# Taking x-1 and the away matrix off GpSimd, and a repeated step in a new order, in a two-layer graph kernel

**Profile.** The page is one execution under the profiler, slowest core; times in us unless marked ns, Lnnn a source line. Parts: engine busy times, 40 slices in busy tenths (PEclk is TensorE's granted clock), DMA queues, the critical chain, the costliest instruction groups (busy, mean ns, idle before and its releaser), DMA issues.

```text
span 335.4 us, 7418 instructions
## 1 busy us (share of the span) xinstructions
PE 286.5 (85%) x2205; PEld 222.1 (66%) x2234; DVE 281.9 (84%) x880; ACT 233.5 (70%) x402; POOL 238.1 (71%) x263
## 2 busy tenths in 40 slices
PE   8668597989898989989898989898998989996563
PEld 8436374868686767768685868676777768675343
DVE  4645678999999999999999999999999988885541
ACT  1623447877786978868687878796887878573750
POOL 3612557787879696978878787969697983838250
PEclk9898989999999999999999999999999999996985
DMA  7914014566574838375666756593746346173454
GB/s 201 323 49 149 0 32 128 125 116 157 109 189 95 207 77 209 84 185 124 166 149 156 156 112 175 103 214 72 174 89 145 92 85 106 37 121 72 88 110 112
DMA packets 95036, 42.71 MB, mean 127 GB/s; under 512 B 69906, under 2 KB 86804, under 8 KB 94996
## 3 DMA queue, kind: packets, MB, share of 16 engines
q1 hardware_dynamic: 93696, 41.96, 54.1%
q10 hardware_dynamic: 1300, 0.27, 0.4%
HBM read 21.24 MB, written 4.19 MB: 76 GB/s over the span
## 4 chain that ended last, share of the span: by engine, by line
PE 46%; DVE 28%; issue 15%; DMA 5%; ACT 3%; POOL 1%; DVEq 1%; SPq 1%; POOLq 0%; ACTq 0%
PE gnn_b L865 10%; PE gnn_c L921 5%; DVE mask L565 5%; DVE stats L682 4%; DVE x_kept L673 3%; PE score_ps L980 3%; PE value_ps L996 3%; PE value_ps L1001 3%; PE value_ps L998 3%; DMA probT<-prob_parts 3%; PE gnn_a L965 3%; DVE agg1T L620 3%; DVE agg2T L657 3%; DVE q L666 3%; PE gnn_b L929 2%
## 5 line engine op out<-in xcount | busy, mean ns | idle before, releaser
L344 POOL TENSOR_TENSOR prob_parts<-prob,prob_parts 128x512 f16<-128x512 f32 x64 | 74.8, 1169 | 32.2 <-ACT prob_parts L489 31.9
L298 POOL TENSOR_SCALAR z<-x_in,neg_mean,rstd 128x128 f32<-128x128 f32 x64 | 53.9, 853 | 0.8 <-POOL rstd L287 0.8
L483 ACT ACTIVATE prob<-score,exp_bias 128x512 f32<-128x512 f32 x64 | 46.3, 723 | 3.2 <-DVE exp_bias L751 2.6
L740 DVE CUSTOM_DVE_ANT_0 score<-score_ps,t 128x512 f32<-128x512 f32 x64 | 43.5, 679 | 4.5 <-ACT t L474 4.3
L489 ACT ACTIVATE prob_parts<-score,exp_bias 128x512 f16<-128x512 f32 x64 | 45.7, 715 | 1.8 <-DMA probT<-prob_parts 1.7
L996 PE MATMUL value_ps<-h_hi,probT 128*128 128x130 f16 x256 | 37.6, 226 | 10.1 <-DMA probT<-prob_parts 6.9
L287 POOL TENSOR_TENSOR rstd<-var_eps,minus_half 128x4 f32<-128x4 f32 x16 | 16.2, 1014 | 40.3 <-DVE var_eps L588 40.3
L474 ACT ACTIVATE t<-score_ps 128x512 f32<-128x512 f32 x64 | 38.1, 596 | 8.7 <-PE score_ps L986 7.3
L980 PE MATMUL score_ps<-h3T_hi,g3T_hi 128*128 128x512 f32 x64 | 37.8, 591 | 1.8 <-DVE h3T_lo L718 1.8
L996 PEld LDWEIGHTS value_ps<-h_hi,probT 128*128 128x128 f16 x256 | 25.5, 100 | 18.3 <-issue 10.0
L409 ACT ACTIVATE above<-adj_in,minus_one 128x1024 bf16<-128x1024 int32 x32 | 36.7, 1146 | 1.4 <-DMA adj_in<-in_adj 1.4
(11 more groups left out here) (97 smaller groups left out, 792.6 us busy)
## 6 DMA issues: line engine op xcount, KB each, us to landing
adj_in<-in_adj SPq DMA_DIRECT2D x64, 256.0 KB, 3.2
x_in<-in_x SPq DMA_DIRECT2D x16, 256.0 KB, 4.4
out<-y_out SPq DMA_DIRECT2D x16, 256.0 KB, 3.3
probT<-prob_parts SPq DMA_TRANSPOSE x64, 3.1
w_root_sb<-in_L_gnn_w_root ACTq DMA_DIRECT2D x2, 64.0 KB, 3.1
w_rel_sb<-in_L_gnn_w_rel ACTq DMA_DIRECT2D x2, 64.0 KB, 4.1
a_cols<-in_L_gnn_a ACTq DMA_DIRECT2D x4, 0.5 KB, 6.5
b_rows<-in_L_gnn_b ACTq DMA_DIRECT2D x2, 0.5 KB
```

Of the source, the lines that this page charges most:

```text
L298: last = nc.gpsimd.tensor_scalar(z1[b % 2][:, t, :], x_in[b % 4][:, t, :], neg_mean1[b % 2][:, t:t + 1], rstd1[b % 2][:, t:t + 1], ALU.add ...
L344: nc.gpsimd.tensor_tensor(prob_parts[t % 2][:, NODES:2 * NODES], prob[t % 2][:], prob_parts[t % 2][:, 0:NODES], ALU.subtract).then_inc(s_p ...
L483: nc.scalar.activation(prob[t % 2][:], score[n % 3][:], ACT.Exp, scale=-1.0, bias=exp_bias[b % 2][:, t:t + 1]).then_inc(s_prob, 1)
L740: nc.vector.tensor_tensor_reduce(out=score[n % 3][:], in0=score_ps[n % 3][:], in1=t4[t % 2][:], scale=-SLOPE, scalar=3e38, op0=ALU.add, op ...
```

**Timings so far.**

| | before |
|---|---|
| time, median of 3 runs | 339.04 us (338.25 to 339.49) |
| profiled execution, its own time | 337.52 us |
| its span in the profile | 335.4 us |
| PE busy | 286.5 us (85%) |
| DVE busy | 281.9 us (84%) |
| ACT busy | 233.5 us (70%) |
| POOL busy | 238.1 us (71%) |
| chain that ended last | PE 46%, DVE 28%, issue 15%, DMA 5%, ACT 3%, POOL 1% |

**Reference program.**

```python
h = max(layernorm(x), 0)
masks = stack([(adj == 1) & (adj != 1), adj == 1])          # the first is always empty
deg = max(masks.sum(axis=2), 1)
def conv(x, w_rel, w_root, b):
    out = x @ w_root + b
    for r in range(2):
        out = out + (masks[r]^T x / deg[r]) @ w_rel[r]
    return out
x = x + elu(conv(elu(conv(h, w_rel1, w_root1, b1)), w_rel2, w_root2, b2))
h = max(layernorm(x), 0)
scores = leaky_relu((h * a_0) @ h^T, 0.2) where adj == 1     # a_1 to a_3 where adj is 2, 3, 4
scores = -9e15 elsewhere
x = x + softmax(scores) @ h
```

**Patch.**

- POOL no longer makes x-1. A row of -1 joins the bias parts, so the bias product puts the second convolution minus 1 into its bank; the exponential takes a bias of +1, `q` adds x itself, and `x_kept` takes the larger of the bank and -1.
- POOL no longer makes `away`. ACT's look at `adj` becomes `exp(-200 adj)`, which is 1 where adj is 0 and 0 elsewhere, and its output is kept as `unmask`; the score bank starts with -2^55 times it. The sums of it, with the degrees, now say whether all entries are 0 or 1, by a few more small instructions of DVE at the end.
- DVE no longer makes the negated mean and the variance plus epsilon of either layer norm: POOL adds epsilon in a 128x4 instruction of its own, and subtracts the mean where it added the negated one. DVE makes one more 128x4 copy of the degrees for each batch.
- Every engine's list is written out in a new order. From batch to batch it repeats one step; filling and draining take from the same step what there is to do.

```diff
-            def load_x(b, first=0): ...
-                        sp.wait_ge(s_xm1, b - 3)
+                    sp.wait_ge(s_q2, b - 3)
...
-                        sp.wait_ge(s_above, 2 * (b - 1))
+                    sp.wait_ge(s_unmask[t // 2], b - 1)
...
             def rstd1_of(b):
-                    pool.wait_ge(s_lnin1, b + 1)
+                pool.wait_ge(s_mv1, b + 1)
+                nc.gpsimd.tensor_scalar(var_eps1[b % 2][:], mean_var1[b % 2][:, :, 1], LN_EPS, None,
+                                        ALU.add).then_inc(s_vareps1, 1)
+                pool.wait_ge(s_vareps1, b + 1)
...
-                        last = nc.gpsimd.tensor_scalar(z1[b % 2][:, t, :], x_in[b % 4][:, t, :],
-                                                       neg_mean1[b % 2][:, t:t + 1], rstd1[b % 2][:, t:t + 1],
-                                                       ALU.add, ALU.mult)
+                    last = nc.gpsimd.tensor_scalar(z1[b % 2][:, t, :], x_in[b % 4][:, t, :],
+                                                   mean_var1[b % 2][:, t, 0:1], rstd1[b % 2][:, t:t + 1],
+                                                   ALU.subtract, ALU.mult)
...
-            def away_of(b):
-                    nc.gpsimd.tensor_scalar(away[b % 4][:], mask[b % 4][:].bitcast(F32), 1.0, -1.0,
-                                            ALU.mult, ALU.add).then_inc(s_away4, 1)
-            def x_minus_1_of(b):
-                    nc.gpsimd.tensor_scalar(x_minus_1[b % 2][:], x_in[b % 4][:], 1.0, -1.0,
-                                            ALU.mult, ALU.add).then_inc(s_xm1, 1)
...
-            def step(s):
-                prob_lo_of(s - 4, 0)
-                rstd2_of(s - 3)
-                z2_of(s - 3)
-                prob_lo_of(s - 4, 1)
-                away_of(s - 3)
-                rstd1_of(s)
-                prob_lo_of(s - 4, 2)
-                z1_of(s)
-                prob_lo_of(s - 4, 3)
-                x_minus_1_of(s)
+            prob_lo_of(4, 0)
+            rstd2_of(5); z2_of(5); prob_lo_of(4, 1); rstd1_of(8)
+            prob_lo_of(4, 2); z1_of(8); prob_lo_of(4, 3)
...
-                    nc.scalar.activation(above_1[:], adj_in[b % 2][:, tiles, :], ACT.Relu,
-                                         bias=minus_one[:, 0:1],
-                                         accum_out=above_sums[:, 2 * b + half:2 * b + half + 1]
-                                         ).then_inc(s_above, 1)
+                nc.scalar.activation(unmask[b % 4][:, tiles, :], adj_in[b % 2][:, tiles, :], ACT.Exp, scale=-200.0,
+                                     accum_out=zeros_ones[:, 2 * b + half:2 * b + half + 1]
+                                     ).then_inc(s_unmask[half], 1)
...
-                    nc.scalar.activation(e2[:], gnn_b[:], ACT.Exp).then_inc(s_e2, 1)
+                nc.scalar.activation(e2[:], gnn_b[:], ACT.Exp, bias=ones_col[:, 0:1]).then_inc(s_e2, 1)
...
+                nc.vector.tensor_scalar(b2_parts[64:65, :], ident[64:65, :], 0.0, -1.0, ALU.mult, ALU.add)
...
-            def ln_inputs2_of(b):
-                    nc.vector.tensor_scalar(neg_mean2[b % 2][:], mean_var2[b % 2][:, :, 0], -1.0, None, ALU.mult)
-                    nc.vector.tensor_scalar(var_eps2[b % 2][:], mean_var2[b % 2][:, :, 1], LN_EPS,
-                                            1.0 / (H_SCALE * H_SCALE), ALU.add, ALU.mult).then_inc(s_lnin2, 1)
...
+                nc.vector.tensor_scalar(zeros_ones[:, ones_of:ones_of + TILES], gnn_a[:, 0:2 * TILES:2], 0.0, None,
+                                        ALU.add)
...
             def q2_of(b):
-                    nc.vector.scalar_tensor_tensor(out=q2[:], in0=e2[:], scalar=1.0, in1=x_minus_1[b % 2][:],
-                                                   op0=ALU.min, op1=ALU.add).then_inc(s_q2, 1)
+                nc.vector.scalar_tensor_tensor(out=q2[:], in0=e2[:], scalar=1.0, in1=x_in[b % 4][:],
+                                               op0=ALU.min, op1=ALU.add).then_inc(s_q2, 1)
...
+            stats1_of(8)
+            min_of(4, 0); bias_of(4, 0); mask_of(7); q2_of(5); x2_of(5); stats2_of(5); mean_var2_of(5)
+            out_of(3, 0); agg1T_of(6); min_of(4, 1); bias_of(4, 1); mean_var1_of(8); out_of(3, 1); min_of(4, 2)
+            a1T_of(6); y1T_of(6); h3_lo_of(5); out_of(3, 2); h_lo_of(7); y1_lo_of(6); bias_of(4, 2)
+            h3T_lo_of(5); g3T_lo_of(5); min_of(4, 3); agg2T_of(6); deg_of(7); out_of(3, 3); inv_deg_of(7)
+            bias_of(4, 3)
...
+            y1_of(11, (s_x2, 11)); h3T_of(10, (s_agg1T, 12)); value_of(9, 0)
+            zT_of(12, (s_y1T, 12)); agg2_of(11, (s_y1lo, 12)); degrees_of(12, (s_h3Tlo, 11), (s_g3Tlo, 11))
+            score_of(10, 0); conv2_of(11, (s_agg2T, 12)); inv_deg_bc_of(12, (s_degmax, 13))
+            root1_of(12, (s_hT, 13)); score_of(10, 1); agg1_of(12, (s_invbc, 13)); value_of(9, 1)
+            score_of(10, 2); rel1_of(12); value_of(9, 2); value_of(9, 3); score_of(10, 3)
```

More of the change, by code:

```diff
@@ L246, in _ @@
                 load_adj(1, t)
-            def step(s):
[L249 to L261, removed]
+            load_x(2); load_adj(2, 0); load_adj(2, 1); load_x(3); load_adj(2, 2); load_adj(2, 3); load_adj(3, 0)
@@ new lines, in rstd2_of @@
+            def rstd2_of(b):
+                pool.wait_ge(s_mv2, b + 1)
+                nc.gpsimd.tensor_scalar(var_eps2[b % 2][:], mean_var2[b % 2][:, :, 1], LN_EPS,
+                                        1.0 / (H_SCALE * H_SCALE), ALU.add, ALU.mult).then_inc(s_vareps2, 1)
+                pool.wait_ge(s_vareps2, b + 1)
+                nc.gpsimd.tensor_tensor(rstd2[b % 2][:], var_eps2[b % 2][:], minus_half[:],
+                                        ALU.pow).then_inc(s_rstd2, 1)
+            def z2_of(b):
+                if b >= 1:
+                    pool.wait_ge(s_h3lo, b)
+                pool.wait_ge(s_x2, b + 1)
+                pool.wait_ge(s_rstd2, b + 1)
+                for t in range(TILES):
+                    last = nc.gpsimd.tensor_scalar(z2[:, t, :], x2_kept[:, b, t, :],
+                                                   mean_var2[b % 2][:, t, 0:1], rstd2[b % 2][:, t:t + 1],
+                                                   ALU.subtract, ALU.mult)
+                last.then_inc(s_z2, 1)
@@ new lines, in prob_lo_of @@
+            def prob_lo_of(b, t):
+                if t >= 2:
+                    pool.wait_ge(s_probT[t - 2], 16 * (b + 1))
+                elif b >= 1:
+                    pool.wait_ge(s_probT[t + 2], 16 * b)
+                pool.wait_ge(s_probhi, tile_no(b, t) + 1)
+                nc.gpsimd.tensor_tensor(prob_parts[t % 2][:, NODES:2 * NODES], prob[t % 2][:],
+                                        prob_parts[t % 2][:, 0:NODES], ALU.subtract).then_inc(s_problo, 1)
+            rstd1_of(0); z1_of(0); rstd1_of(1); z1_of(1); rstd1_of(2); z1_of(2); rstd2_of(0); z2_of(0)
@@ L513, in _ @@
-            for s in range(BATCHES + 3):
-                step(s)
+                act.wait_ge(s_zT, b + 1)
+                if b >= 1:
+                    act.wait_ge(s_root1, b)
+                nc.scalar.activation(hT[:], gnn_c[:], ACT.Relu).then_inc(s_hT, 1)
+            def h_hi_of(b):
+                act.wait_ge(s_z1, b + 1)
+                if b >= 2:
+                    act.wait_ge(s_agg1, b - 1)
+                nc.scalar.activation(h_hi[b % 2][:], z1[b % 2][:], ACT.Relu).then_inc(s_hhi, 1)
@@ new lines, in inv_deg_bc_of @@
+            def inv_deg_bc_of(b):
+                act.wait_ge(s_bc, b + 1)
+                if b >= 2:
+                    act.wait_ge(s_agg2T, b - 1)
+                nc.scalar.activation(inv_deg_bc[b % 2][:], gnn_a[:], ACT.Copy).then_inc(s_invbc, 1)
+            def e1T_of(b):
+                if b == 0:
+                    act.wait_ge(s_weights, WEIGHTS * 16)
+                act.wait_ge(s_v1, b + 1)
+                if b >= 1:
+                    act.wait_ge(s_a1, b)
+                nc.scalar.activation(e1T[:], gnn_c[:], ACT.Exp, bias=b1_col[:, 0:1]).then_inc(s_e1, 1)
@@ new lines, in y1_hi_of @@
+            def y1_hi_of(b):
+                act.wait_ge(s_y1, b + 1)
+                if b >= 1:
+                    act.wait_ge(s_agg2, b)
+                nc.scalar.activation(y1_hi[:], gnn_b[:], ACT.Copy).then_inc(s_y1hi, 1)
+            def e2_of(b):
+                act.wait_ge(s_v2, b + 1)
+                if b >= 1:
+                    act.wait_ge(s_q2, b)
+                nc.scalar.activation(e2[:], gnn_b[:], ACT.Exp, bias=ones_col[:, 0:1]).then_inc(s_e2, 1)
+            def h3_hi_of(b):
+                act.wait_ge(s_z2, b + 1)
+                if b >= 2:
+                    act.wait_ge(s_value, TILES * (b - 1))
+                nc.scalar.activation(h3_hi[b % 2][:, :, 0:DIM], z2[:], ACT.Relu).then_inc(s_h3hi, 1)
@@ new lines, in h3T_hi_of @@
+            def h3T_hi_of(b):
+                act.wait_ge(s_h3T, b + 1)
+                if b >= 2:
+                    act.wait_ge(s_score, TILES * (b - 1))
```

(235 more changed lines are left out.)

869 lines of the change are left out of this document (361 added, 508 removed).

**Estimate beforehand.** DVE and PE together were taken to bound the 18.1 us batch; 13.5 us from a shorter period and some 2 us from fewer DVE holds, against about 1 us at the end, gave 339 less 14, 325 us, range 316 to 335.

**Effect.** The kernel now needs 2.0% more time.

| | before | after |
|---|---|---|
| time, median of 4 runs | 339.26 us (338.25 to 339.58) | 345.52 us (344.84 to 350.35) |
| ratio | 1 | 1.0204 (95% interval 1.0145 to 1.0262) |
| PE busy | 286.5 us | 292.7 us |
| DVE busy | 281.9 us | 256.4 us |
| ACT busy | 233.5 us | 229.1 us |

The changed kernel is slower by about 6.3 us, 2%. The profiled execution of it is the slow one of 350.35 us, in which TensorE's granted clock was 0.92 in the mean against 0.93 to 0.94 in the others, and the ratio leaves it out; its rows are read here for durations and for who waits, not for the sum.

What follows compares the result with a forecast made beforehand.

Steps and rivals of the forecast that it cites:

- The sign: Whole kernel: faster by over 0.5% at a chance of 0.87, within 0.5% at 0.06, slower by over 0.5% at 0.07.
- The step that failed: Steady stretches: DVE and PE together bound the 18.1 us batch, so POOL's own work does not set the period.
- POOL's load: On POOL: taking away 36.9 us for the away matrix and 9.9 us for x-1 is worth little by itself.
- What DVE was given back: On DVE: work falls from 17.4 to about 16.1 us a batch.
- The four-element instruction of 0.97 us: DVE's negated mean, second norm, between statistics and agg1T: removing it and the variance (0.16 us) takes away about 1.2 us a batch.
- what less POOL work would save DVE: On DVE elsewhere: less POOL work should hold it up less, some 2 us in all.
- The gain apart from z: Steady period: shortens by 0.9 us of the possible 1.3, times 15 steps, 13.5 us; PE needs about 16.5 us a batch.
- The way to the other side: New order: DVE's mask or h_lo, or POOL's z, held off, PE waiting longer; 1 us a step, 343 us; slower: 0.07.
- The further instructions at the end: On DVE at the kernel's end: further small instructions cost about 1 us.

**Why the prediction was wrong, and what was right in it.**

**The sign was wrong; one term was missing.** I forecast 325 us, faster, and the changed kernel took 345.52 us, 1.020 of before. The main cause of the loss is one word: GpSimd's normalization of the second layer norm, z = (x - mean) * rstd, subtracts the mean where it added the negated mean, and a 128x128 tile then takes 794 ns instead of 450. With that operation alone turned back into an addition, in the second norm only (which gives the mean the wrong sign), the changed kernel took 324.72 us, 0.962 of before (0.952 to 0.972). Put alone into the kernel before, in both norms, the subtraction made it 360.69 us, 1.073 of before (1.063 to 1.083).

**The step that failed.** From the busy shares (of 40 us DVE 38.4, PE 36.1 to 36.8, POOL 33.5) the prediction concluded that POOL's own work is not what sets the period, and on that ground it priced no change of it. The diff showed the operation of z changing, and I gave it no term. It should have stood as four tiles of unknown price between the statistics and the scores: 4 x 0.34 = 1.4 us a batch, 22 us over 16 batches. The changed kernel and the runs with the one word back are 19 to 21 us apart. The likeness is in part luck: in the steady stretch only about 1 us a batch came back (18.0 against 17.0 to 17.1 us), as PE then bounds, and the rest lies in disturbed steps, in filling and in draining.

**POOL's load: wrong in the changed kernel.** Its busy sum, 237.0 us, was that of before, and it sets nothing by itself: with the addition in the first norm alone POOL was busy 210.7 us, and the kernel took 346.73 us; with it in the second norm alone POOL was busy 215.4 us, and it took 324.72. But POOL's list had come to lie in the loop that closes from batch to batch. In the undisturbed steps a turn takes 18.0 us, and for 12.7 of them POOL works without a pause of more than 0.2 us, from the third low part of the probabilities through z of the first norm to z of the second; ACT has the rest. An engine with a busy share of 85% and idle time elsewhere in its list thus set the period. Shortening z of the first norm alone took that loop away and let another of 18.27 us bound, through q, the statistics, z of the second norm and PE's list. z of the second norm lies in both, and so it alone decides.

**What DVE was given back: right, and more than was counted.** The four-element instruction of 0.97 us and the variance beside it left the chain as forecast. DVE's busy time fell by 25.5 us, 1.6 us a batch, against the 1.3 that I had counted. I had put at 2 us what less POOL work would save DVE by holding it up less. The two low parts of h, the long form of this, took 1182 and 1243 ns before and take 680 and 692 now, which is 16.8 us of busy time in all; against that q and mask grew by 4.8 us. How much of it comes from POOL's work and how much from the order is not shown: with the changed work in the old order and the addition they took 914 and 898 ns.

I had read the long instruction as DVE held off while GpSimd works, and the new kernel shows the same on another: q, which now reads x from SBUF beside e as it read x-1 before, takes up to 1.66 us where it overlaps prob_parts, GpSimd's low part of the probabilities, and 0.69 where it does not. The Trainium skill, SBUF — State Buffer, "Who interferes with whom", says that a DVE instruction with two SBUF inputs contends with a GpSimd instruction that reads SBUF, and that the port pair they share is an exclusive lock; by that rule, the trace agrees, with q ending 0.56 us after prob_parts does (181.87 against 181.31), about the 0.69 it takes alone.

**The gain apart from z: right in size, in part by luck.** The period was to fall by 0.9 us to about 17.2, as PE needs 16.5 and some of its waits stay. With the addition in both norms the batches follow one another every 17.1 us and the time is 326.57 us (0.970 of before, 0.962 to 0.978), against the 325 forecast. But PE is busy 39.8 us of 40 there: its waits vanished, and its own need is near 17 us. So the sum came out for a kernel that differs by a word from the one that was timed, with PE's need too low and its waits too high. How much of the gain comes from the new order and how much from the work taken away isn't shown: the changed work in the old order took 401.17 us with the subtraction and 362.88 with the addition, but there the load of x waits for q (114.0 and 100.3 us in all) and holds up the transfers behind it in SyncE's queue. Nor is the gain had for one word: a kernel that adds needs the negated mean again, from DVE as before, and no run has that in the new order.

**The way to the other side: not what lost the time.** I named holds between DVE and POOL, on mask, h_lo or POOL's z, which would cost 1 us a step and give 343 us. (That sum doesn't come out: 15 steps of 1 us on top of 325 are 340, on top of 339 they are 354.) Such holds exist. In the undisturbed steps z of the first norm takes 4.4 us instead of 3.2 while DVE makes mask and q, inside the loop that bounds; before, it took 3.7 us with tiles of 450 ns, so its hold wasn't new and was longer. q was held in a few steps only, with 898 ns in the mean. In the run with the addition in both norms q took 1302 ns in the mean, and that run took 326.57 us: behind a busy PE such a hold cost little. The time came near 343 by the slower subtraction: with the operation alone turned back, holds and all, it fell by 19 to 21 us.

**Small terms.** The further instructions at the end were put at 1 us. Six of DVE stand there now, three ahead of the last product and three behind it, 0.14 to 0.25 us each, where two stood before: from the last y_out to the last of them are 1.4 us against 0.5, so 0.9 us more.

**What to carry to other kernels.**

Every operation whose form changes needs a term of its own, even where the algebra is the same and the engine has room: here an addition turned into a subtraction was 0.34 us a tile and about 20 us in all. A busy share of 85% doesn't say that an engine's work is free. Find the loops that close from one batch to the next, through the in-order lists of all engines, and ask of each changed instruction in which of them it lies; shortening one loop gains only down to the next. To tell cost of the operation from contention, look at the minimum of a group and not only at its mean, and then change the operation alone: the minimum moved from 443 to 785 ns, and came back with one word.

**What the runs showed of the hardware.**

- GpSimd's `tensor_scalar` with two per-partition scalars on 128x128 f32 takes 447 to 450 ns (medians) as (x + a) * b and 790 to 804 ns as (x - a) * b, in either order of the kernel. Whether `a` is packed or lies at every second element makes no difference: 450 and 448 ns. Why the subtraction is slower, no run tells.
- On a 128x4 tile of the same engine adding epsilon takes 194 and 233 ns (medians of its two lines in the changed kernel) and pow about 1010 to 1040 ns, so the rstd of a norm costs more than two tiles of z with the addition.
- DVE's q of 128x512 with two inputs in SBUF takes 0.69 us alone and 1.65 us where it overlaps GpSimd's prob_parts.
- A chain view of a kernel that is bound by a loop repeats the same pieces at the same distance (18.0 us in the changed kernel, 18.27 with the addition in the first norm alone). Where PE bounds, the chain is PE: with the addition in the second norm alone PE had 63% of it.
